# One GpSimd addition of 2048 columns in place of two of 1024, in the softmax sums of an attention kernel

## The chip, the cores and the metric

The kernel runs on one core of a Trainium2 chip. The metric is the device time of one execution in microseconds. The engines of the core are named TensorE (PE in the rows; PEld is its weight load), VectorE (DVE), ScalarE (ACT), GpSimd (POOL) and SyncE (SP, which only issues DMAs here). Each has its own queue of instructions and works through it in order; between the engines only semaphores order the work.

## What is computed

Input x has 16 samples of 384 channels and 32 x 32 = 1024 positions, in fp32. Two layers are added to it, one after the other:

```
x = x + attention(groupnorm(x))      # 12 heads of 32 channels, all 1024 x 1024 pairs
x = x + clustering(groupnorm(x))     # 8 heads of 48, positions in 4 quads of 256

attention:   q, k, v = x Wqkv;  a = softmax(q k^T / sqrt(32));  out = (a v) Wproj + b
clustering:  sim = sigmoid(beta + alpha * cosine(centre, token))   # 16 centres per quad and head
             sim is kept only at the largest centre of each token;
             agg = (sim v + vc) / (sum of sim + 1);  out = (sim^T agg) Wp + b
```

What the change touches is the denominator of the softmax: the sum over all 1024 keys of the weights exp(score - maximum).

## The kernel before

**Windows and steps.** The kernel goes through 16 windows, one per sample, and a tail. In window w the attention of sample w runs and, woven between it, the clustering layer of sample w - 1 and the preparation of sample w + 1. Window 0 ("first") has no clustering layer, windows 1 to 14 are "full", window 15 ("last") prepares nothing, and the tail does the clustering layer of the last sample alone. A window has SPAN = 48 steps: 3 groups of four heads, 2 halves of 512 queries each, 8 blocks of 128 keys each. So one step S handles one block of 128 keys (on the partitions) for 512 queries and four heads (on 4 x 512 = 2048 columns), and eight steps in a row belong to the same output.

**A step.** TensorE computes a score tile 128 x 512 for each of the four heads (`scores`, L718), with the maximum already subtracted through two additional rows of the product. ScalarE takes the exponential of each (`weights`, L891) and writes it into `prob`, a ring of six buffers of 1024 columns, two heads in each; step S uses buffers 2S % 6 and (2S + 1) % 6, so that the ring holds three steps. One step later TensorE multiplies the weights with the values (`weighted_values`, L733). Between the scores TensorE computes score tiles of coming groups a second time for their maxima (`max_tile`, L513), and VectorE reduces each (L974). Those and all other work items go through four PSUM banks in turn: the item i may start only when item i - 4 has been taken by ScalarE or VectorE.

**The sums.** GpSimd adds up the weights over the eight key blocks of a group of steps in `psums` (128 x 2 x 1024, L1270 to L1283). In the second step of eight (S % 8 == 1) it adds the buffers of this step and of the one before; in the six after that it adds this step's buffers to `psums`. It does so in two halves p = 0, 1 of 1024 columns (two heads each): half 0 starts when the second exponential of the step is there (`exp_done` at 4S + 2), half 1 when the fourth is (4S + 4). Each half has a semaphore, `sum_done[p]`. In steps with S % 8 == 1 a half also waits until the denominators of the eight steps before have been computed from `psums` (the item "den": four small matmuls at L631, in steps 9, 17, 25, 33, 41 and 1), because `psums` is written over.

ScalarE waits for `sum_done[h // 2]` ahead of each exponential (L890), for the sum of three steps earlier, as the buffer is then used again; for the buffers of a step with S % 8 == 0 it waits for the sum of the step after it, which is two steps earlier. In 18 steps (`VECTOR_ADDS`: eight of the first window, ten of the last) VectorE adds half 1 instead (L1188), and GpSimd has half 0 alone.

**Other work of GpSimd** comes after a step's sums in its queue: the scaling of an attention output by the reciprocal denominators (L1241, once in eight steps), the reciprocal norms by power -0.5 (L1266, four in a window, for L1118 on VectorE in the next step), and small powers for the normalizations (L1245, L1251, L1257, L1261). `all_done` makes some of these wait for the last `sum_done`.

**VectorE's similarity** (`similarity`, L1134 to L1152) picks the largest centre of each token, four times in a window (once per quad), in two consecutive steps. Its operations are put behind VectorE's other items one by one: least (L1137), is_equal (L1141) and multiply (L1143) in the first step; reciprocal (L1146), reduce (L1148), is_equal (L1150) and multiply (L1152) in the second. L1141, L1143, L1150 and L1152 are tensor_tensor operations of 128 x 256 whose inputs both lie in SBUF. VectorE also adds the projected outputs to the residual (L1130), takes reciprocals of the denominators (L1161) and splits queries and keys in a high and a low part (L986, L987).

Of the kernel before, what the change touches and what calls it, by code (L numbers as in the profile page):

```python
# [48 lines left out]
def attention_work(g, s, kind):  # L49
# [3 lines left out]
    S = 16 * g + s  # L53
    for H, at in enumerate(DEN_AT):
        if at == S and (H < 5 or kind != "first"):
            out.append(("den", H))
    if s == 5:
# [82 lines left out]
def sums(S):  # L140

    return 7 * (S // 8) + S % 8
# [5 lines left out]
def vector_adds(kind, S):  # L148

    return S in VECTOR_ADDS.get(kind, ())  # L150
# [3 lines left out]
def vector_extras(kind):  # L154
    at = [[] for _ in range(SPAN)]
    for H, n in enumerate(DEN_AT):
        if kind == "tail" and H < 5 or kind == "first" and H == 5:
            continue
        for i, later in enumerate((1, 1, 2, 2) if H == 5 else (1, 2, 2, 3) if H == 4 else (1, 2, 3, 4)):
            at[n + later].append(("recip", (H, i)))  # L160
# [98 lines left out]
def conv_kernel(nc, x, qkv_t, proj_t, proj_b, wf_t, bf, wv_t, bv, wp_t, bp, alpha, beta, consts, y):  # L259
    f32, f32r = mybir.dt.float32, mybir.dt.float32r  # L260
    ALU, ACT, AX = mybir.AluOpType, mybir.ActivationFunctionType, mybir.AxisListType
    ctx = ExitStack()
    with ctx:
        def sb(name, shape, dt=f32):
            return ctx.enter_context(nc.sbuf_tensor(name, shape, dt))

        def sem(name):
            return ctx.enter_context(nc.semaphore(name))
# [29 lines left out]
        prob = sb("prob", [P, 6, N])  # L298
        psums = sb("psums", [P, 2, N])
# [49 lines left out]
        exp_done = sem("exp_done")  # L349
        pv_done = sem("pv_done")  # L350
        sum_done = [sem(f"sum_done_{p}") for p in range(2)]
# [3 lines left out]
        work_ready = sem("work_ready")  # L355
# [864 lines left out]
        def _(pool):  # L1220
# [4 lines left out]
            def window(win):  # L1225
# [43 lines left out]

                for S in range(SPAN):  # L1270
                    if S % 8 and win.attends:
                        for p in range(1 if vector_adds(win.kind, S) else 2):
                            pool.wait_ge(exp_done, win.count(192, 4 * S + 2 * p + 2))
                            if S % 8 == 1:
                                if S > 1 or win.second:
                                    H = (S // 8 - 1) % 6
                                    pool.wait_ge(work_ready, win.ready(win.number(("den", H))))
                                so_far = prob[:, (2 * S - 2 + p) % 6, :]
                            else:
                                pool.wait_ge(sum_done[p], win.count(42, sums(S - 1)))  # L1280
                                so_far = psums[:, p, :]
                            nc.gpsimd.tensor_tensor(psums[:, p, :], so_far, prob[:, (2 * S + p) % 6, :],  # L1282
                                                    ALU.add).then_inc(sum_done[p], 1)  # L1283
                    for kind, a in extras[S]:
                        extra(S, kind, a)

            window(Window("first", 0))
            for w in range(1, SAMPLES - 1):
                window(Window("full", w))
            window(Window("last", SAMPLES - 1))  # L1290
            window(Window("tail", SAMPLES))

# [49 lines left out]
```

## Time and profile before

| | |
|---|---|
| median of 3 runs | 4704.81 us (4704.39 to 4705.74) |
| the profiled execution's own time | 4699.63 us |
| its span in the trace | 4697.8 us |
| TensorE busy with matmuls | 4554.6 us (97%) |
| VectorE busy | 3320.6 us (71%) |
| ScalarE busy | 2397.8 us (51%) |
| GpSimd busy | 3489.6 us (74%), 1554 instructions |
| GpSimd's additions of 1024 columns | 1326 instructions, 2680.7 + 454.3 us |
| mean granted clock of TensorE | 0.988 of 2.4 GHz |

The profile is of one execution. Its span reaches from the first to the last instruction. The busy time of an engine is the time in which one of its instructions ran; an instruction of VectorE that is held up after it has begun counts as busy for that time too. A chain of waits is followed back from the last instruction, at each step to what released it, so it names the work that set the end; a wait between two engines is put down to the instruction that came last.

### The profile page before, as it was taken

To read this page: it belongs to the slowest core of one execution; us is meant where nothing else is said; L and a number is where in the kernel's file an instruction comes from. 1 tells how busy PE (TensorE), PEld (TensorE's weight loads), DVE (VectorE), ACT (ScalarE), POOL (GpSimd) and SP (SyncE) were. 2 spreads that over 40 slices of the span, in tenths; PEclk is the share of its full clock that TensorE was granted. 3 is DMA by queue.
4 is the path that set the end of the run, shared out by engine and by line. 5 is a ranking of instruction groups with operands and counts; after the bars stand their busy time and mean duration, and the time that the engine had idled before them with its cause. 6 is when DMAs were issued, how large, how long until landed. Compare 5 with 4: busy or idle time off the path is not lost.

```text
span 4697.8 us, 67830 instructions
## 1 busy us (share of the span) xinstructions
PE 4554.6 (97%) x23129; PEld 2531.7 (54%) x23129; DVE 3320.6 (71%) x5754; ACT 2397.8 (51%) x4887; POOL 3489.6 (74%) x1554
## 2 busy tenths in 40 slices
PE   7999999999999999999999999999999999999997
PEld 3455555555555555555555555555555555555544
DVE  5877677776777667776777776767777677766773
ACT  2545445455554545545455554544545555454552
POOL 2888777777877777777777777877777787777771
PEclk9999999999999999999999999999999999999998
DMA  4221121212212121122211212112121221212100
GB/s 115 52 68 43 53 64 44 68 37 69 55 48 57 41 76 48 45 55 55 65 48 41 70 42 71 41 53 63 45 67 37 68 56 47 57 41 71 31 25 21
DMA packets 132536, 253.03 MB, mean 54 GB/s; under 512 B 37216, under 2 KB 41824, under 8 KB 132192
## 3 DMA queue, kind: packets, MB, share of 16 engines
q1 hardware_dynamic: 132192, 248.69, 20.0%
q8 instruction: 186, 3.05, 0.3%
q14 instruction: 158, 1.29, 0.1%
HBM read 70.81 MB, written 25.17 MB: 20 GB/s over the span
## 4 chain that ended last, share of the span: by engine, by line
PE 79%; DVE 15%; issue 3%; ACT 2%; SPq 1%; POOL 0%; DMA 0%; ACTq 0%; POOLq 0%; DVEq 0%
PE bank L513 13%; PE bank L733 13%; PE bank L718 12%; PE bank L520 11%; PE bank L526 6%; PE bank L667 6%; DVE mx L974 6%; PE bank L653 5%; PE bank L673 3%; PE bank L685 2%; PE bank L678 2%; DVE simm L1141 2%; PE bank L631 1%; DVE rden L1161 1%; DVE simm L1143 1%
## 5 line engine op out<-in xcount | busy, mean ns | idle before, releaser
L1282 POOL TENSOR_TENSOR psums<-psums,prob 128x1024 f32<-128x1024 f32 x1134 | 2680.7, 2387 | 362.2 <-ACT prob L891 346.8
L974 DVE TENSOR_REDUCE mx<-bank 128x1 f32<-128x512 f32 x3072 | 1983.5, 676 | 569.7 <-PE bank L513 544.6
L891 ACT ACTIVATE prob<-bank 128x512 f32<-128x512 f32 x3072 | 1622.1, 603 | 499.4 <-PE bank L718 492.1
L513 PE MATMUL bank<-ks,qs 96*128 96x512 f32 x3072 | 1372.4, 448 | 34.8 <-DVE mx L974 19.5
L718 PE MATMUL bank<-qs,ks 98*128 98x512 f32 x3072 | 1364.3, 445 | 8.5 <-ACT prob L891 6.8
L1282 POOL TENSOR_TENSOR psums<-prob 128x1024 f32<-128x1024 f32 x192 | 454.3, 2386 | 728.1 <-PE bank L631 638.8
L733 PE MATMUL bank<-prob,vt 128*32 128x512 f32 x6144 | 820.1, 606 | 0.0
L513 PEld LDWEIGHTS bank<-ks,qs 96*128 96x128 f32 x3072 | 586.4, 191 | 401.1 <-DVE mx L974 128.9
L718 PEld LDWEIGHTS bank<-qs,ks 98*128 98x128 f32 x3072 | 585.5, 191 | 279.2 <-issue 91.6
L520 PE MATMUL bank<-xn,wqkv 128*128 128x512 f32 x1152 | 550.7, 615 | 4.8 <-ACT xn L777 3.9
L520 PEld LDWEIGHTS bank<-xn,wqkv 128*128 128x128 f32 x1152 | 213.4, 193 | 284.1 <-issue 250.7
L1161 DVE RECIPROCAL rden<-rden 128x128 f32<-128x128 f32 x384 | 361.6, 943 | 6.0 <-ACT rden L827 5.1
L673 PE MATMUL bank<-xn,wf 128*128 128x256 f32 x1152 | 292.9, 392 | 36.1 <-DVE xr L1130 27.0
L526 PE MATMUL bank<-wqkv,xn 128*128 128x256 f32 (+2 forms) x1488 | 310.4, 345 | 8.9 <-DVE mx L974 8.8
L526 PEld LDWEIGHTS bank<-wqkv,xn 128*128 128x128 f32 x1488 | 229.7, 190 | 156.5 <-DVE mx L974 98.3
L667 PE MATMUL bank<-wv,xn 128*128 128x384 f32 x768 | 291.7, 519 | 0.8
L673 PEld LDWEIGHTS bank<-xn,wf 128*128 128x128 f32 x1152 | 212.0, 191 | 122.5 <-DVE xr L1130 40.0
L653 PE MATMUL bank<-ao,wproj 128*128 128x512 f32 x576 | 269.4, 605 | 0.0
L733 PEld LDWEIGHTS bank<-prob,vt 128*32 128x32 f32 x6144 | 121.0, 108 | 252.7 <-ACT prob L891 182.4
L838 ACT ACTIVATE sqt<-bank,cols 128x256 f32<-128x256 f32 x192 | 90.9, 474 | 285.2 <-PE bank L673 285.2
L841 ACT ACTIVATE vt<-bank 128x384 f32<-128x384 f32 x128 | 62.8, 491 | 300.1 <-PE bank L667 299.7
L1266 POOL TENSOR_TENSOR rn<-nsq,cst 128x16 f32<-128x16 f32 x64 | 185.9, 2905 | 39.6 <-DVE nsq L1104 39.5
(114 smaller groups left out, 3469.0 us busy)
## 6 DMA issues: line engine op xcount, KB each, us to landing
ks<-kst SPq DMA_DIRECT2D x576, 128.0 KB, 2.3
qs<-qst SPq DMA_DIRECT2D x1152, 64.0 KB, 2.0
xc<-x SPq DMA_DIRECT2D x75, 512.0 KB, 3.6
xr<-x SPq DMA_DIRECT2D x96, 256.0 KB, 3.2
y<-xr SPq DMA_DIRECT2D x96, 256.0 KB, 2.3
qs<-nmp SPq DMA_DIRECT2D x192, 8.0 KB, 1.9
wqkv<-qkv_t SPq DMA_DIRECT2D x3, 576.0 KB, 8.1
xr<-x SPq DMA_DIRECT2D x3, 512.0 KB, 4.3
```

Source lines behind the costliest of these rows:

```text
L513: return mm(out, qs[0:96, half_buf, h, qt * P:qt * P + P], ks[0:96, buf, h, kh * 512:kh * 512 + 512], start=True, stop=True)
L520: last = mm(out[:, :], wqkv[:, k, w0 + g * P:w0 + g * P + P], xn[:, k, n0:n0 + 512], start=(k == 0), stop=(k == KC - 1))
L526: last = mm(out[:, 0:c1 - c0], xn[:, k, t * P:t * P + P], wqkv[:, k, 2 * C + c0:2 * C + c1], start=(k == 0), stop=(k == KC - 1))
L653: last = mm(out[:, :], wproj[:, k, oc * P:oc * P + P], ao[:, k, half * 512:half * 512 + 512], start=(k == 0), stop=(k == KC - 1))
L667: last = mm(out[:, 0:C], xn1[:, k, hf * P:hf * P + P], wv[:, k, :], start=(k == 0), stop=(k == KC - 1))
L673: last = mm(out[:, 0:QT], wf[:, k, d * P:d * P + P], xn1[:, k, :], start=(k == 0), stop=(k == KC - 1))
L718: mm(score[(4 * S + h) % 3][:, :], ks[0:KROWS, win.ks(g), h, kb * P:kb * P + P], qs[0:KROWS, (2 * g + half) % 3, h, :], start=True, stop=T ...
L733: last = mm(obank[r, :], vt0[:, tkb, tg * P + 32 * h:tg * P + 32 * h + 32], prob[:, (2 * T + h // 2) % 6, (h % 2) * 512:(h % 2) * 512 + 51 ...
L891: nc.scalar.activation(prob[:, (2 * S + h // 2) % 6, (h % 2) * 512:(h % 2) * 512 + 512], score[(4 * S + h) % 3][:, :], ACT.Exp, scale=SCAL ...
L974: return v.tensor_reduce(mx[:, half, i, m % 2:m % 2 + 1], out[:, :], AX.X, ALU.max)
L1161: ins = v.reciprocal(r, r)
L1282: nc.gpsimd.tensor_tensor(psums[:, p, :], so_far, prob[:, (2 * S + p) % 6, :], ALU.add).then_inc(sum_done[p], 1)
```

## The change

GpSimd's two additions of a step become one of 128 x 2 x 1024 = 2048 columns, over both halves of `psums` and two neighbouring buffers of `prob`. It waits for the fourth exponential of the step (where VectorE adds half 1: for the second, and it covers half 0 alone, as before). It waits for the `sum_done` of both halves of the step before. When it is done it counts up `sum_done[0]`; GpSimd then waits for that very count and counts up `sum_done[1]` from its queue.

```diff
                 for S in range(SPAN):
                     if S % 8 and win.attends:
-                        for p in range(1 if vector_adds(win.kind, S) else 2):
-                            pool.wait_ge(exp_done, win.count(192, 4 * S + 2 * p + 2))
-                            if S % 8 == 1:
-                                if S > 1 or win.second:
-                                    H = (S // 8 - 1) % 6
-                                    pool.wait_ge(work_ready, win.ready(win.number(("den", H))))
-                                so_far = prob[:, (2 * S - 2 + p) % 6, :]
-                            else:
+                        pairs = 1 if vector_adds(win.kind, S) else 2
+                        pool.wait_ge(exp_done, win.count(192, 4 * S + 2 * pairs))
+                        if S % 8 == 1:
+                            if S > 1 or win.second:
+                                H = (S // 8 - 1) % 6
+                                pool.wait_ge(work_ready, win.ready(win.number(("den", H))))
+                            so_far = prob[:, (2 * S - 2) % 6:(2 * S - 2) % 6 + pairs, :]
+                        else:
+                            for p in range(pairs):
                                 pool.wait_ge(sum_done[p], win.count(42, sums(S - 1)))
-                                so_far = psums[:, p, :]
-                            nc.gpsimd.tensor_tensor(psums[:, p, :], so_far, prob[:, (2 * S + p) % 6, :],
-                                                    ALU.add).then_inc(sum_done[p], 1)
+                            so_far = psums[:, 0:pairs, :]
+                        ins = nc.gpsimd.tensor_tensor(psums[:, 0:pairs, :], so_far,
+                                                      prob[:, (2 * S) % 6:(2 * S) % 6 + pairs, :], ALU.add)
+                        ins.then_inc(sum_done[0], 1)
+                        if pairs == 2:
+                            pool.wait_ge(sum_done[0], win.count(42, sums(S)))
+                            pool.sem_inc(sum_done[1], 1)
                     for kind, a in extras[S]:
                         extra(S, kind, a)
```

## Rows read from the trace of the kernel before

**Rows 1.** The page's chain that ended last: share of the span by line.

```profile
PE bank L513 13%; PE bank L733 13%; PE bank L718 12%; PE bank L520 11%; PE bank L526 6%; PE bank L667 6%; DVE mx L974 6%; PE bank L653 5%; PE bank L673 3%; PE bank L685 2%; PE bank L678 2%; DVE simm L1141 2%; PE bank L631 1%; DVE rden L1161 1%; DVE simm L1143 1%
```

**Rows 2.** Waits: who waited for whom: us in total, times, longest us.

```profile
ACT prob L891 <- POOL psums L1282: 0.7, 2, 0.6
...
DVE ch_a L1118 <- POOL rn L1266: 9.2, 3, 3.1
```

**Rows 3.** The page's groups on GpSimd: busy us, mean ns, idle before, releasers.

```profile
L1282 POOL TENSOR_TENSOR psums<-psums,prob 128x1024 f32<-128x1024 f32 x1134 | 2680.7, 2387 | 362.2 <-ACT prob L891 346.8 <-DVE psums L1188 9.8
...
L1241 POOL TENSOR_TENSOR ao<-ao,rden 128x512 f32<-128x512 f32 x96 | 123.8, 1289 | 9.3 <-DVE rden L1161 9.3
```

**Rows 4.** The same groups on VectorE: operations with two inputs in SBUF.

```profile
L1141 DVE TENSOR_TENSOR simm<-ch_a,least 128x256 f32<-128x256 f32 x64 | 82.0, 1281 | 0.2
...
L1152 DVE TENSOR_TENSOR simm<-simm,share 128x256 f32<-128x256 f32 x64 | 71.2, 1112 | 0.2
...
L1143 DVE TENSOR_TENSOR simm<-simm,cst 128x256 f32<-128x256 f32 x64 | 66.0, 1031 | 0.2
...
L1188 DVE TENSOR_TENSOR psums<-psums,prob 128x1024 f32<-128x1024 f32 x18 | 49.2, 2735 | 3.9 <-ACT prob L891 3.8
L1150 DVE TENSOR_TENSOR simm<-simm,mw 128x256 f32<-128x256 f32 x64 | 47.1, 736 | 0.2
```

**Rows 5.** One line's instructions, L1141: duration ns shortest, median, longest.

```profile
L1141 DVE TENSOR_TENSOR simm<-ch_a,least x64: 424/1053/2833, 429.1 to 4683.3; 128x256 f32<-128x256 f32 x64
```

**Rows 6.** Chain of waits from 2434 to 2448 us, share by line.

```profile
by line: DVE mx L974 39.7%; issue 13.7%; DVE simm L1152 12.9%; DVE simm L1143 12.7%; DVE simm L1150 9.8%; DVE simm L1141 7.5%; DVE least L1137 2.4%; DVE mw L1148 2.1%; DVE nmp L981 2.0%; DVE share L1146 1.7%; DVE nmp L980 1.4%
```

**Rows 7.** Timeline, first set: start us, length us, engine, line [idle before].

```profile
2435.74 7.41 POOL L1282 TENSOR_TENSOR psums<-psums,prob 128x1024 f32<-128x1024 f32 x3 [0.30 <-ACT prob L891]
...
2437.35 1.05 DVE L1141 TENSOR_TENSOR simm<-ch_a,least 128x256 f32<-128x256 f32 x1
...
2439.04 1.85 DVE L1143 TENSOR_TENSOR simm<-simm,cst 128x256 f32<-128x256 f32 x1
...
2443.11 1.26 POOL L1241 TENSOR_TENSOR ao<-ao,rden 128x512 f32<-128x512 f32 x1
...
2443.30 1.36 DVE L1150 TENSOR_TENSOR simm<-simm,mw 128x256 f32<-128x256 f32 x1
...
2444.33 0.61 ACT L891 ACTIVATE prob<-bank 128x512 f32<-128x512 f32 x1
...
2445.30 1.89 DVE L1152 TENSOR_TENSOR simm<-simm,share 128x256 f32<-128x256 f32 x1
```

**Rows 8.** Timeline, second set of the same window.

```profile
2474.77 2.06 ACT L891 ACTIVATE prob<-bank 128x512 f32<-128x512 f32 x4
...
2478.57 2.54 DVE L1141 TENSOR_TENSOR simm<-ch_a,least 128x256 f32<-128x256 f32 x1
...
2484.41 2.06 ACT L891 ACTIVATE prob<-bank 128x512 f32<-128x512 f32 x4
...
2487.31 0.90 DVE L1150 TENSOR_TENSOR simm<-simm,mw 128x256 f32<-128x256 f32 x1
...
2488.77 1.94 DVE L1152 TENSOR_TENSOR simm<-simm,share 128x256 f32<-128x256 f32 x1
```

**Rows 9.** Timeline, third set of the same window.

```profile
2514.13 2.07 ACT L891 ACTIVATE prob<-bank 128x512 f32<-128x512 f32 x4 [0.83 <-PE bank L718]
...
2517.43 1.23 DVE L1141 TENSOR_TENSOR simm<-ch_a,least 128x256 f32<-128x256 f32 x1
...
2519.49 1.67 DVE L1143 TENSOR_TENSOR simm<-simm,cst 128x256 f32<-128x256 f32 x1
...
2522.70 1.58 ACT L891 ACTIVATE prob<-bank 128x512 f32<-128x512 f32 x3 [0.16 <-PE bank L718]
...
2525.64 0.42 DVE L1150 TENSOR_TENSOR simm<-simm,mw 128x256 f32<-128x256 f32 x1
...
2528.18 0.69 DVE L987 TENSOR_TENSOR qst<-bank,qst 128x512 fp32r<-128x512 f32 x1 [2.12 <-ACT qst L816]
```

## The prediction

> **What bounds the kernel now.** I read the chain of waits first. It names the work that ended last: here it is TensorE's lines almost throughout, but VectorE stands in it with L974, the maxima, 6%, and with two lines of the similarity, L1141 2% and L1143 1% [rows 1]. GpSimd has no line of weight there. The waits between engines say the same from the other side: ScalarE's exponentials, whose buffers GpSimd frees, waited 0.7 us in all for it, and VectorE waited 9.2 us for GpSimd's reciprocal norms [rows 2]. So GpSimd's own speed is not what is paid for.
>
> Then the groups of instructions. An addition of 1024 columns takes 2387 ns, here 1134 times (the first sums of the groups of eight steps, 192 more, have a row of their own that isn't needed); the scaling of 512 columns takes 1289 ns [rows 3]. On VectorE I looked at operations whose inputs both lie in SBUF. The four 128x256 ones of the similarity, 64 times each, take 1281, 1031, 736 and 1112 ns in the mean, though they are the same size [rows 4]; the shortest L1141 takes 424 ns, its median 1053, the longest 2833 [rows 5]. 2833 - 424 = 2409 ns is one GpSimd addition. The excess over 424 ns is 64 x (857 + 607 + 312 + 688) ns = 158 us. The timeline shows where it comes from: GpSimd's scaling runs from 2443.11 to 2444.37, and L1150, begun at 2443.30, runs 1.36 us until 2444.66, 0.29 us longer [rows 7]. So a VectorE operation of this kind that meets a running GpSimd operation ends 0.28 us behind its end; one that meets none takes 0.42 us (L1150 at 2525.64) [rows 9]. The Trainium skill (SBUF — State Buffer, Who interferes with whom) gives this rule: a VectorE instruction with two SBUF inputs contends with a GpSimd instruction that reads SBUF, whichever comes first holds the shared port for its whole length, and the other is blocked fully. By that rule too, what counts is the length of one GpSimd instruction; the trace agrees, with 2409 ns as the longest wait.
>
> These waits are partly on the path: in the 14 us of the first set of a window, all four similarity lines stand in the chain, 43% of it together [rows 6].
>
> **The change, part by part.** (a) Duration. From 512 to 1024 columns an operation grows by 2387 - 1289 = 1098 ns; one of 2048 should take 2387 + 2 x 1098 = 4583 ns, against 4774 for two [rows 3]. Bounds: 4.4 us, if a second half gained more than the first, and 4.8, if nothing is saved. I take 4.58, the straight line through the nearest two rows. Less GpSimd busy time is worth nothing by itself: nobody waits for it. In a sentence by itself: the Trainium skill (GPSIMD Engine Reference, Elementwise — side-by-side cycle accounting) has 4497 ns for an fp32 addition of 2048 columns; by it every blocked operation below would end 0.09 us sooner and the sum be some 4 us lower.
>
> (b) Start. The merged operation waits for the step's fourth exponential, where the first half waited for the second one. Four of them run in 2.06 us [rows 8], so it starts about 1.0 us later and ends 1.0 - 0.2 = 0.8 us later where GpSimd was idle. The first half's sum comes 1.0 + 2.2 = 3.2 us later. ScalarE asks for it three steps later, for the first step of a group two (steps stand 8 to 10 us apart in [rows 8, 9]); at 0.7 us waited so far I cost it at 0, with 0 to +10 us for the range. Queued behind the wait on GpSimd are scalings, powers and norms; VectorE waits for the norms, 3 times so far [rows 2], and 0.8 us on each of some of 64 is at most 20 us; I take 0. The denominators on TensorE come more than a step after the last sum of their group: 0.
>
> (c) The new wait on its own semaphore and the increment of the second: GpSimd can't start the next operation under the end of the last. No row shows this very wait; the 0.2 us that merging saves and the wait are of one size, and GpSimd stood idle for 362 us before these additions [rows 3], so I take 0, and for the range the bounds of (b).
>
> (d) The port. This is the part that counts. I go through one full window, with four sets of four operations. What they wait there agrees with the means of all windows: L1143 1.43 + 1.25 = 2.7 us against 64 x 0.607 / 15 = 2.6, L1152 1.47 + 1.52 = 3.0 against 64 x 0.688 / 15 = 2.9 [rows 4, 7 to 9]. So the windows repeat.
>
> Set 1 [rows 7]. The step's second half started at 2435.74, just behind the fourth exponential, so the merged operation runs there from 2435.74 to 2440.32. L1141, begun 2437.35, ends at 2440.60, not 2438.40: +2.20. The next pair has its exponentials already, so its merged operation holds the port from 2440.63 to 2445.21; L1143 comes at 2439.04 + 2.20 and ends at 2445.49, not 2440.89: +4.60. Now TensorE is starved, and the fourth exponential after it (ended 2444.94) moves to 2449.5; GpSimd does the scaling and runs dry. L1150 comes at 2447.90, finds the port free and takes 0.42: +3.66; L1152 at 2448.96 likewise: it ends at 2449.38, not 2447.19. Net **+2.2 us**, all on the path by [rows 6].
>
> Set 2 [rows 8]. Exponentials end at 2476.83; merged 2476.91 to 2481.49; L1141 ends 2481.77, not 2481.11: +0.66. The next ones end at 2486.47 + 0.66; merged 2487.21 to 2491.79; L1150 comes at 2487.97 and ends 2492.07, not 2488.21: +3.86. L1152 comes at 2492.63, free: it ends 2493.05, not 2490.71: +2.34. TensorE has the chain here, with a little slack: I take **+1.9**, from 0.66 (all later hidden) to 2.34.
>
> Set 3 [rows 9]. Exponentials end at 2516.20; merged 2516.28 to 2520.86; L1141 +2.48. L1143 comes at 2521.97, free: it ends 2522.39, not 2521.16: +1.23. The next exponentials end at 2524.28 + 1.23; merged 2525.59 to 2530.17; L1150 ends 2530.45, not 2526.06: +4.39. VectorE was idle 2.12 us before L987, so that starts at 2530.47, not 2528.18: +2.3. I take **+2.1**, from 1.2 to 2.3.
>
> Set 4 is left with 0.1 us of waiting: L1141's 64 x 0.857 / 15 = 3.66 us a window less 0.63, 2.12 and 0.81 in the other sets. Its blocked operation comes just ahead of an addition's end; it can at most pay one half more, 2.2 us, once, and only TensorE's slack decides: **+0.2**, from 0 to 2.2.
>
> Sum: 2.2 + 1.9 + 2.1 + 0.2 = 6.4 us per window, in 14 full windows 90 us. The last window has ten steps whose second half VectorE adds, so that GpSimd's operations stay short there: +3. Those 18 additions of VectorE (L1188) take 2735 ns, with two SBUF inputs too [rows 4]; a full block by 4.58 us neighbours could add up to 2.2 us to each: 0 to 40 us, I take +4, as in such a step GpSimd's own addition stays at 2.39 us. The first window has no similarity, and the tail no additions. Total **+97 us**. On the profiled execution's 4699.6 us that is 4796.6; the median of the runs lies 5.2 us above it, so **4802 us**.
>
> **The rivals.** *The port keeps every peak.* If GpSimd didn't run dry inside a set, because its backlog is longer than I think, or ScalarE were late too, the peaks would stay: 4.6 + 3.9 + 4.4 + 1.1 = 14 us per window, +196, 4900 us. For it: in set 1 GpSimd does three halves without a pause. Against: its additions depend on exponentials that the same blocked VectorE holds up.
>
> *The waits are absorbed.* Two operations of a set behind one GpSimd operation pay once, not twice, as in set 3; if TensorE's work covers sets 2 and 3 and only set 1 half counts, it is 0 to 2.5 us per window: 0 to +35, 4723 in the middle. For it: TensorE has most of the chain [rows 1].
>
> *Faster: the port is free when VectorE comes.* The merged operation starts only behind the fourth exponential, so the port is free up to then. What now lies on the path is 4.5 us in set 1, 2.1 in set 2 (L1141), 2.1 in set 3 per window, 8.7 x 14 = 122 us. It decides whether L1141 comes before the fourth exponential's end plus 0.08 us. Now it comes 1.6, 1.7 and 1.2 us behind [rows 7 to 9]; if the schedule settles with half of them ahead, it is -60: 4645 us. Against: the order of L1141 and the exponentials in a step is given by the same maxima, and 1.2 us is more than what shifts them.
>
> *The change doesn't do what it says*, in that 2048 columns cost as two instructions with a turn at the port between them. Then sets stay as they are, and it is 4700 to 4715; it is in the second rival's chance.
>
> **How the numbers follow.** Forecast 0.60 (4740 to 4860), the peaks kept 0.12 (4860 to 4930), absorbed 0.18 (0.08 of it within 0.2%, which is 9.4 us and about what a measurement can tell from no change; 0.10 slower), faster 0.10. So faster 0.10, same 0.08, slower 0.82. The range 4712 to 4890 holds the forecast, the slower part of the third and most of the peaks: 0.8.
>
> **What would show each step.** L1282 should be 558 + 96 instructions or so of about 4.58 us beside single ones of 2.39; L1141's longest near 0.42 + 4.6 us, its mean above 2 us; L1150 longer in sets 2 and 3, L1152 shorter; the excess of the four lines well over 158 us; ScalarE's wait for GpSimd still near nothing. Similarity lines of VectorE should have more of the chain. If ScalarE or TensorE wait for sums instead, (b) was wrong; if the excess grows and the time doesn't, the path was; if L1141's longest stays at 2.8 us, the port is given up between halves.

## The result and the profile after

| | before | changed |
|---|---|---|
| median | 4705.05 us (4704.39 to 4705.74) | 4910.86 us (4908.4 to 4912.14) |
| ratio | | 1.0437 (95%: 1.0419 to 1.0455) |
| profiled execution, its span | 4699.63, 4697.8 us | 4911.15, 4909.3 us |
| TensorE busy, idle in that span | 4554.6, 143.2 us | 4616.7, 292.6 us |
| mean granted clock of TensorE | 0.988 | 0.976 |

The change makes the kernel 206 us slower. The forecast had the sign, the wait for the port and +97 us; the time lies 21 us above its range. GpSimd itself got lighter: 3387.7 us busy in place of 3489.6. TensorE ran the same 23129 matmuls; of the 211 us by which the span grew, 149 are time in which it was idle and 62 are time in which its matmuls ran longer. (The ends of matmuls are modelled in the trace, so the split is near, not exact. The mean granted clocks give the same size as an estimate: 0.024 x 4909 less 0.012 x 4698 is 61 us of full clock not granted.)

The page of the changed kernel, its chain of waits by engine and by line (the second line answers to [rows 1]):

```profile
PE 71%; DVE 21%; issue 3%; POOL 2%; ACT 2%; SPq 1%; DMA 0%; ACTq 0%; POOLq 0%; DVEq 0%
PE bank L513 12%; PE bank L733 12%; PE bank L718 10%; PE bank L520 8%; DVE mx L974 6%; PE bank L667 6%; PE bank L526 5%; PE bank L653 5%; DVE simm L1141 3%; PE bank L673 3%; DVE simm L1150 3%; PE bank L685 2%; PE bank L678 2%; DVE simm L1152 2%; POOL psums L1283 1%
```

VectorE's share of the chain, 15% before, is now 21%. L1150 and L1152, which had no place in [rows 1], now stand there with 3% and 2%. GpSimd's own addition has 1%. The groups of instructions, GpSimd first and then VectorE (busy us, mean ns, idle time before), which answer to [rows 3] and [rows 4]:

```profile
L1283 POOL TENSOR_TENSOR psums<-psums,prob 128x2048 f32<-128x2048 f32 x558 | 2537.4, 4547 | 677.3 <-ACT prob L891 623.8 <-POOLq L1288 27.9 <-DVE psums L1188 23.1
L1283 POOL TENSOR_TENSOR psums<-prob 128x2048 f32<-128x2048 f32 x96 | 438.0, 4562 | 672.0 <-PE bank L631 515.7 <-ACT prob L891 144.5 <-PE bank L513 11.8
```

```profile
L1141 DVE TENSOR_TENSOR simm<-ch_a,least 128x256 f32<-128x256 f32 x64 | 174.0, 2719 | 0.2
L1152 DVE TENSOR_TENSOR simm<-simm,share 128x256 f32<-128x256 f32 x64 | 140.8, 2199 | 0.2
L1150 DVE TENSOR_TENSOR simm<-simm,mw 128x256 f32<-128x256 f32 x64 | 134.3, 2099 | 0.2
L1143 DVE TENSOR_TENSOR simm<-simm,cst 128x256 f32<-128x256 f32 x64 | 84.9, 1326 | 0.2
...
L1188 DVE TENSOR_TENSOR psums<-psums,prob 128x1024 f32<-128x1024 f32 x18 | 31.8, 1769 | 7.6 <-POOLq L1288 7.5
```

One addition of 2048 columns takes 4547 ns, 227 less than two of 1024. (The Trainium skill, GPSIMD Engine Reference, Elementwise — side-by-side cycle accounting, has 4497 ns for this addition; the measured one is 1% longer.) The four similarity operations went from 266 to 534 us: L1141 from 1281 to 2719 ns, L1150 from 736 to 2099. The additions of VectorE (L1188) went the other way, from 2735 to 1769 ns. The waits between engines, answering to [rows 2]:

```profile
ACT prob L891 <- POOL psums L1283: 7.0, 5, 2.1
```

ScalarE waited 7.0 us for sums in the whole kernel, and VectorE waited 9.2 us for the norms, as before. So the later sums are not what costs the time.

**One window.** The same window as in [rows 7 to 9], now some 100 us later. The timeline of its first set (start us, length us, engine, line):

```profile
2536.98 4.56 POOL L1283 TENSOR_TENSOR psums<-psums,prob 128x2048 f32<-128x2048 f32 x1 [0.53 <-ACT prob L891]
...
2538.61 3.21 DVE L1141 TENSOR_TENSOR simm<-ch_a,least 128x256 f32<-128x256 f32 x1
...
2541.80 4.53 POOL L1283 TENSOR_TENSOR psums<-psums,prob 128x2048 f32<-128x2048 f32 x1 [0.27 <-POOLq L1288]
...
2542.47 4.15 DVE L1143 TENSOR_TENSOR simm<-simm,cst 128x256 f32<-128x256 f32 x1
...
2548.65 0.60 ACT L891 ACTIVATE prob<-bank 128x512 f32<-128x512 f32 x1 [2.79 <-PE bank L718]
2549.02 0.41 DVE L1150 TENSOR_TENSOR simm<-simm,mw 128x256 f32<-128x256 f32 x1
2549.33 4.50 POOL L1283 TENSOR_TENSOR psums<-psums,prob 128x2048 f32<-128x2048 f32 x1 [1.49 <-ACT prob L891]
...
2550.08 4.04 DVE L1152 TENSOR_TENSOR simm<-simm,share 128x256 f32<-128x256 f32 x1
```

L1141 begins 1.6 us into the addition of step 21 and ends 0.28 us behind it (2541.82 against 2541.54). L1143 meets the addition of step 22: 4.15 us. L1150 finds the port free: 0.41. So far the forecast's durations (3.25, 4.25 and 0.42 us) hold to 0.1 us. Then the step's fourth exponential runs from 2548.65 to 2549.25, the addition starts at 2549.33, and L1152, begun 0.75 us behind that, takes 4.04 us. The forecast had L1152 first.

The second and third set:

```profile
2584.66 3.14 DVE L1141 TENSOR_TENSOR simm<-ch_a,least 128x256 f32<-128x256 f32 x1
...
2594.01 4.03 DVE L1150 TENSOR_TENSOR simm<-simm,mw 128x256 f32<-128x256 f32 x1
...
2598.59 0.40 DVE L1152 TENSOR_TENSOR simm<-simm,share 128x256 f32<-128x256 f32 x1
```

```profile
2625.63 3.79 DVE L1141 TENSOR_TENSOR simm<-ch_a,least 128x256 f32<-128x256 f32 x1
...
2635.63 4.03 DVE L1150 TENSOR_TENSOR simm<-simm,mw 128x256 f32<-128x256 f32 x1
```

L1143 takes 0.41 us in both, between the lines shown. Here the forecast's L1141, L1143, L1150 and, in the second set, L1152 are met as well: it said 3.20, 0.42, 4.10, 0.42 us for the second and 3.71, 0.42, 3.58 for the third, of which only the last is off by more than 0.1 us. The fourth set, in the changed kernel and in the one before:

```profile
2665.03 1.60 DVE L1141 TENSOR_TENSOR simm<-ch_a,least 128x256 f32<-128x256 f32 x1
...
2672.20 4.55 POOL L1283 TENSOR_TENSOR psums<-prob 128x2048 f32<-128x2048 f32 x1 [5.84 <-PE bank L631]
...
2672.33 4.70 DVE L1152 TENSOR_TENSOR simm<-simm,share 128x256 f32<-128x256 f32 x1
```

```profile
2560.86 0.42 DVE L1152 TENSOR_TENSOR simm<-simm,share 128x256 f32<-128x256 f32 x1
2560.91 2.56 POOL L1282 TENSOR_TENSOR psums<-prob 128x1024 f32<-128x1024 f32 x1 [6.93 <-PE bank L631]
```

Before, L1152 began 0.05 us ahead of GpSimd's addition, took its 0.42 us, and GpSimd waited. Now it comes 0.13 us behind, and takes 4.70. An operation that had won the port by 0.05 us had no wait in the trace of before, and so no term in the sum.

**TensorE and its clock.** The timeline of VectorE and GpSimd doesn't show what their waits do to TensorE. Busy time of the engines in stretches of the first set; PEclk is the share of TensorE's full clock that was granted. First the changed kernel:

```profile
core 0: us, PE busy (x) PEld busy (x) DVE busy (x) ACT busy (x) POOL busy (x), PEclk, DMA share, GB/s
...
2542.40:2546.60 4.20, 1.20 (x4) 0.68 (x4) 4.20 (x2) 3.41 (x7) 3.96 (x2) 1.00 0.00 0
2546.60:2550.60 4.00, 3.20 (x11) 0.89 (x12) 3.90 (x9) 0.60 (x1) 2.51 (x2) 0.52 0.00 0
2550.60:2553.40 2.80, 2.80 (x7) 2.26 (x8) 2.80 (x1) 0.02 (x1) 2.80 (x1) 0.50 0.00 0
```

Then the kernel before, in its first set:

```profile
2442.00:2446.00 4.00, 4.00 (x21) 2.44 (x21) 3.93 (x7) 3.78 (x9) 4.00 (x3) 1.00 0.00 0
```

While L1143 waits, TensorE has 1.20 us of work in 4.2 us, since no PSUM bank is handed back: its next L513 waits 3.60 us for the L974 that stands behind L1143 on VectorE. Behind that the granted clock is 0.52 and 0.50: 1.2 in place of 2.4 GHz. Before, with waits of half the length, TensorE was busy all through and the clock stayed at 1.00. The chain of waits of the changed kernel behind L1143 (start us, us, what):

```profile
2548.62 1.87 PE bank L733 x8
2550.48 2.86 PE bank L673 x6
...
2555.40 1.00 PE bank L733 x8
```

The eight matmuls of L733 take 1.87 us on the chain, and 1.00 in the next step at full clock; the six of L673 take 2.86, against 1.30 to 1.56 on the chain of the kernel before. L1150 and L1152 are not on this part of the chain: L1152's 4.04 us lie beside TensorE's slow matmuls.

How much of the set is idle time and how much is the clock shows in the stretch from its L1141 to the L1141 of the second set. First a window of before in which the clock was full throughout this stretch, then the changed kernel:

```profile
1576.68:1616.18 39.50, 39.34 (x216) 22.74 (x212) 27.69 (x43) 23.08 (x47) 31.31 (x15) 1.00 0.13 34
2538.61:2584.66 46.05, 42.04 (x216) 24.04 (x212) 33.45 (x43) 23.32 (x47) 31.45 (x9) 0.93 0.11 30
```

The 216 matmuls are the same. The stretch grew by 6.55 us: TensorE is idle for 4.01 us in place of 0.16, which makes 3.85, and its matmuls run 2.70 us longer. TensorE had next to no idle time here before. So, by these rows, there was nothing for the now shorter wait of L1150 to give back, at whatever clock.

**Where 206 us are.** From one set's L1141 to the next the window of before has 41.22, 38.86 and 36.33 us (2437.35, 2478.57, 2517.43 in [rows 7 to 9], and 2553.76), and then 170.54 to the next window's; the changed one has 46.05, 41.0 and 39.4, and 173.97. The two starts a window later:

```profile
2724.30 1.05 DVE L1141 TENSOR_TENSOR simm<-ch_a,least 128x256 f32<-128x256 f32 x1
```

```profile
2839.00 3.23 DVE L1141 TENSOR_TENSOR simm<-ch_a,least 128x256 f32<-128x256 f32 x1
```

Together +13.4 us a window (300.39 against 286.95), and 14 x 13.4 = 188 of the 211 us by which the span grew. Most of the other 23 lie in the last window: from its first L1141 to the tail's it takes 205.51 us in place of 185.92; they were not taken apart. By sets it is 4.8 + 2.1 + 3.1 + 3.4. One correction: both kernels have one short stretch of half clock in most windows that does not come from the longer waits. In this window of before it falls behind the first set, in the changed one ahead of it:

```profile
2451.00:2455.50 4.50, 4.50 (x9) 1.96 (x9) 0.17 (x1) 0.00 (x0) 0.00 (x0) 0.62 0.35 85
```

```profile
2516.00:2519.00 3.00, 3.00 (x7) 1.49 (x6) 1.26 (x3) 0.00 (x0) 2.20 (x1) 0.51 0.14 33
```

TensorE was not starved ahead of either: it had 2.84 us of work in the 3.00 us before 2451 in the kernel before, and 4.00 in 4.00 before 2516 in the changed one. Windows of before that have this stretch in the same place as the changed kernel differ from it by 6.5 us in the first set and 1.7 in the fourth (39.50 and 172.22 us in window 5 of before, 46.05 and 173.97 in window 8 of the changed kernel). So per window: **6.5, 2.1, 3.1 and 1.7 us**, where the forecast had 2.2, 1.9, 2.1 and 0.2. In the last three nearly all of it is idle time of TensorE: 1.7, 2.8 and 1.5 us, by the busy times of the same stretches.

### The profile page after: what moved, and what is told of

The parts are those of the page before. It is cut to its first block, busy times and chain, and to the rows that moved or that the text cites. A ratio compares the mean times of both kernels' runs of the same rounds, so it can differ in the third digit from the quotient of the medians.

```text
span 4909.3 us, 67207 instructions
## 1 busy us (share of the span) xinstructions
PE 4616.7 (94%) x23129; PEld 2553.6 (52%) x23129; DVE 3566.8 (73%) x5754; ACT 2410.0 (49%) x4887; POOL 3387.7 (69%) x900
## 4 chain that ended last, share of the span: by engine, by line
PE 71%; DVE 21%; issue 3%; POOL 2%; ACT 2%; SPq 1%; DMA 0%; ACTq 0%; POOLq 0%; DVEq 0%
PE bank L513 12%; PE bank L733 12%; PE bank L718 10%; PE bank L520 8%; DVE mx L974 6%; PE bank L667 6%; PE bank L526 5%; PE bank L653 5%; DVE simm L1141 3%; PE bank L673 3%; DVE simm L1150 3%; PE bank L685 2%; PE bank L678 2%; DVE simm L1152 2%; POOL psums L1283 1%
## 5 line engine op out<-in xcount | busy, mean ns | idle before, releaser
L1283 POOL TENSOR_TENSOR psums<-psums,prob 128x2048 f32<-128x2048 f32 (+1 forms) x576 | 2583.6, 4485 | 692.6 <-ACT prob L891 637.5
L974 DVE TENSOR_REDUCE mx<-bank 128x1 f32<-128x512 f32 x3072 | 1981.4, 675 | 581.7 <-PE bank L513 556.8
L513 PE MATMUL bank<-ks,qs 96*128 96x512 f32 x3072 | 1390.6, 454 | 134.8 <-DVE mx L974 100.0
L1283 POOL TENSOR_TENSOR psums<-prob 128x2048 f32<-128x2048 f32 x96 | 438.0, 4562 | 672.0 <-PE bank L631 515.7
L513 PEld LDWEIGHTS bank<-ks,qs 96*128 96x128 f32 x3072 | 592.3, 193 | 528.5 <-DVE mx L974 224.3
L733 PE MATMUL bank<-prob,vt 128*32 128x512 f32 x6144 | 833.9, 615 | 0.0
L673 PE MATMUL bank<-xn,wf 128*128 128x256 f32 x1152 | 311.1, 410 | 76.4 <-DVE xr L1130 70.9
L673 PEld LDWEIGHTS bank<-xn,wf 128*128 128x128 f32 x1152 | 222.9, 201 | 177.2 <-DVE xr L1130 82.1
L733 PEld LDWEIGHTS bank<-prob,vt 128*32 128x32 f32 x6144 | 121.6, 108 | 263.3 <-ACT prob L891 175.8
```

The source lines that it names most:

```text
L513: return mm(out, qs[0:96, half_buf, h, qt * P:qt * P + P], ks[0:96, buf, h, kh * 512:kh * 512 + 512], start=True, stop=True)
L673: last = mm(out[:, 0:QT], wf[:, k, d * P:d * P + P], xn1[:, k, :], start=(k == 0), stop=(k == KC - 1))
L733: last = mm(obank[r, :], vt0[:, tkb, tg * P + 32 * h:tg * P + 32 * h + 32], prob[:, (2 * T + h // 2) % 6, (h % 2) * 512:(h % 2) * 512 + 51 ...
L974: return v.tensor_reduce(mx[:, half, i, m % 2:m % 2 + 1], out[:, :], AX.X, ALU.max)
L1283: ins = nc.gpsimd.tensor_tensor(psums[:, 0:pairs, :], so_far, prob[:, (2 * S) % 6:(2 * S) % 6 + pairs, :], ALU.add)
```

## The experiments

Each kernel ran on the same chip as runs of the kernel before, whose median was 4701 to 4705 us; the ratios are against those.

**1. Halves, but late.** It separates the length of one operation from everything else that the change does.

```diff
-                        ins = nc.gpsimd.tensor_tensor(psums[:, 0:pairs, :], so_far,
-                                                      prob[:, (2 * S) % 6:(2 * S) % 6 + pairs, :], ALU.add)
+                        for p in range(pairs):
+                            ins = nc.gpsimd.tensor_tensor(psums[:, p, :], so_far[:, p, :],
+                                                          prob[:, (2 * S) % 6 + p, :], ALU.add)
```

> Two additions of 1024 columns as before, but both behind the fourth exponential, and with the changed kernel's signalling: one count behind the second addition, a wait of GpSimd on its own semaphore, then the second count. Only the length of one operation differs from the changed kernel. Theory (VectorE is blocked for the length of one GpSimd operation): near the kernel before, 4705 to 4760 us; the longest L1141 stays near 2.8 us. Rival (the later start, the later sums and GpSimd's own wait cost the time): near the changed kernel, 4880 to 4920 us.

Measured: 4707.06 us, ratio 1.0005 (0.9996 to 1.0014). The longest L1141 fell from 3787 ns in the changed kernel to 2169, less than one half's length:

```profile
L1141 DVE TENSOR_TENSOR simm<-ch_a,least x64: 424/1081/2169, 435.4 to 4688.8; 128x256 f32<-128x256 f32 x64
```

Taken together, the later start, the later sums and GpSimd's wait on itself cost nothing that can be measured. All the loss hangs on one operation being 4.55 us long in place of two of 2.38. The later start does move things, though: the four similarity operations take 351.5 us here in place of 266.3 before, and the time is the same. So the sum of the waits at the port is no measure of the time; what counts is whether TensorE runs out of work (154.9 us idle here, 143.2 before, 292.6 in the changed kernel) and at what clock it works.

**2. and 3. Nothing to block.** The four similarity operations are replaced by reductions with one input, in the kernel before and in the changed one. Of the edit only L1141's line is shown:

```diff
-                        link(v.tensor_tensor(hmview(simm), hmview(ch_a), over_centres(least), ALU.is_equal))
+                        link(v.tensor_reduce(mw[:, :], hmview(ch_a), AX.X, ALU.min))
```

> The kernel before, with the similarity's four operations of two SBUF inputs (L1141, L1143, L1150, L1152) replaced by reductions of the same 128x256 with one input, which take about as long when nothing blocks them (404 against 424 ns). The similarity is not computed. Theory: L1141 and L1143 had 3% of the chain, 0.42 us each aside; the time falls by 60 to 120 us to 4585 to 4645 us, and none of the four is longer than 0.45 us. Rival: within 20 us of 4705.

> The changed kernel with the same replacement; the similarity is not computed. Theory: with nothing to block, merging costs next to nothing: within 15 us of the run with halves and one input. Rival (later start, later sums, own wait): 150 to 200 us above that run. A third possibility, that half of it is the clock alone and has nothing to do with the similarity, would leave 50 to 100 us.

Measured: 4637.95 us (0.9856, 0.984 to 0.9872) with halves, 4636.71 us (0.9846, 0.9823 to 0.987) merged. One of the four groups of the merged one, the others are alike (406 to 409 ns):

```profile
L1144 DVE TENSOR_REDUCE mw<-ch_a 128x16 f32<-128x256 f32 x64 | 26.2, 409 | 0.2
```

With nothing to block, merging costs nothing: all 206 us go through these four lines, the clock's part included. And without them the kernel before is 67 us faster, so its waits cost nearly that already (a reduction is 15 ns shorter than an unblocked similarity operation, at most 4 us in all). Of that, 40 us are idle time of TensorE: 102.8 us in place of 143.2.

**4. Merged everywhere but beside the sets.**

```diff
+                        if S not in (21, 22, 23, 27, 28, 29, 33, 34, 35, 39, 41, 42):
...
+                        else:
...
```

In this cut, under the condition stands the addition of the changed kernel, under "else" the two of the kernel before.

> GpSimd's additions are merged in all steps but 21 to 23, 27 to 29, 33 to 35, 39, 41 and 42, where VectorE's similarity runs beside them; 30 of 42 pairs in a window stay merged. Theory: within 25 us of the kernel before (4705 us). Rival (a price of every merged addition): 30/42 of the 206 us, some 4850 us.

Measured: 4668.42 us, ratio 0.9925 (0.9911 to 0.994). Not only is the loss gone; the kernel is 36 us faster than before, 12 us below what was expected at least. The four similarity operations take longer than before in sum, 290 us against 266; TensorE is idle 12 us less and its matmuls take 18 us less, at a mean granted clock of 0.991. One place where it gains is the second set's first step. There L1141 now begins 0.13 us ahead of the second half's addition, as the timeline shows:

```profile
1612.56 0.46 DVE L1141 TENSOR_TENSOR simm<-ch_a,least 128x256 f32<-128x256 f32 x1
1612.69 2.54 POOL L1301 TENSOR_TENSOR psums<-psums,prob 128x1024 f32<-128x1024 f32 x1
```

In the kernel before it began 0.09 us behind (2478.57 in [rows 8]) and waited for all of it:

```profile
2478.48 2.35 POOL L1282 TENSOR_TENSOR psums<-psums,prob 128x1024 f32<-128x1024 f32 x1
```

L1141 is 2.1 us shorter, and from it to the third set's L1141 it takes 37.43 us in place of 38.86 in [rows 8, 9], 1.4 us a window or 20 of the 36 us. The rest was not taken apart. It is a meeting of two schedules, not a saving of GpSimd's.

**5. The converse.** The same condition with `S in`.

> The converse of merging outside the sets: the addition is merged only in steps 21 to 23, 27 to 29, 33 to 35, 39, 41 and 42, 12 of a window's 42. Theory: nearly the whole loss is here, 4870 to 4920 us. Rival (a price of every merged addition): 12/42 of 206 us, 4764 us.

Measured: 4854.8 us, ratio 1.0311 (1.0294 to 1.0328). 12 of 42 steps bring 150 us, 2.5 times what a price per addition would give, but 15 us less than I expected at least. Step 38 is a pair of halves here, so the fourth set's L1141 isn't late and L1152 begins 0.06 us ahead of the addition again: that set costs nothing (1.7 x 14 = 24 us). The two parts do not add up: merging outside the sets alone brought 36 us, merging inside them alone costs 150, and both together cost 206. Of the 56 us between this kernel and the changed one, 28 are matmuls that run longer and 27 idle time of TensorE (busy 4588.3, idle 265.4 us here); beyond the fourth set's 24 they were not taken apart.

**6. The first set alone.** The same with `S in (21, 22, 23)`.

> The kernel before with the addition merged in steps 21, 22 and 23 alone, beside the first of the four similarity sets. Step by step the changed kernel loses 6.5 us per full window there, 14 times: 91 us. Theory: 4780 to 4810 us. The forecast's own figure for this set, 2.2 us, would give 4736 us.

Measured: 4795.07 us, ratio 1.0188 (1.0172 to 1.0203): +90 us, 6.4 per full window. The forecast's 2.2 us for this set would have given +31. Against before, TensorE is idle 55 us more (198.4 us) and its matmuls take 40 us more (4595.1 us).

**7. and 8. Which wait of it.** With `S in (21, 22)`, and with `S == 23`.

> The kernel before with the addition merged in steps 21 and 22 alone: L1141 and L1143 of the first set meet merged additions, L1152 meets one of 1024 columns again. If the loss of the first set (90 us with all three steps merged) is in the first two waits and the half clock that TensorE is granted after them, most of it stays: 4770 to 4795 us, with the granted clock at half in step 23. If it is in the third wait of 3.6 us, which the forecast did not have: 4720 to 4750 us.

> The kernel before with the addition merged in step 23 alone: L1152 then comes 0.3 us behind its start and waits some 4.3 us in place of 1.47. Theory: plus 2.9 us per window on the path, 14 times, and no fall of the clock beyond that of before: 4735 to 4755 us. Rival (the starved TensorE is granted half the clock here too): 4760 to 4790 us.

Measured: 4793.16 us (1.019, 1.0175 to 1.0205) and 4773.17 us (1.0146, 1.0131 to 1.0161). The third wait is worth nothing: without it, the time is 4793 in place of 4795 us, and TensorE is idle and busy nearly as long as with it (195.7 and 4594.8 us). The first two make it all. With step 23 alone L1152 waits 4.14 us, 2.7 more than before, 38 us in 14 windows; measured are 72. The rival of that run was right, and the theory, which had no fall of the clock, was not. Its stretches (as above):

```profile
1614.00:1618.00 4.00, 1.61 (x27) 0.86 (x27) 4.00 (x5) 0.57 (x1) 1.45 (x1) 1.00 0.02 4
1618.00:1622.00 4.00, 3.84 (x15) 3.29 (x15) 1.29 (x5) 0.39 (x1) 0.00 (x0) 0.54 0.34 84
1622.00:1626.00 4.00, 4.00 (x7) 1.64 (x6) 0.00 (x0) 0.17 (x1) 0.00 (x0) 0.60 0.45 111
```

TensorE has 1.61 us of work in 4, then a clock of 0.54 and 0.60. One wait of 4.14 us did it here, and the rest of the loss is as large again (72 - 38 = 34 us, 2.4 per window). TensorE's own times agree: idle 33 us more than before (176.6 us), and 41 us more for the same matmuls (4596.0 us). The losses of 7 and 8 (92 and 72) don't add up to that of 6 (90): while TensorE works through its backlog at half clock, VectorE's later wait starves it of nothing.

**9. Shorter operations.** Each half as two additions of 512 columns.

```diff
-                            nc.gpsimd.tensor_tensor(psums[:, p, :], so_far, prob[:, (2 * S + p) % 6, :],
-                                                    ALU.add).then_inc(sum_done[p], 1)
+                            for c in (slice(0, 512), slice(512, 1024)):
+                                ins = nc.gpsimd.tensor_tensor(psums[:, p, c], so_far[:, c], prob[:, (2 * S + p) % 6, c], ALU.add)
+                            ins.then_inc(sum_done[p], 1)
```

> Four additions of 512 columns in a step (1.29 us each, one count behind each second one), starts as before. Theory: no wait for the port is longer than about 1.6 us; of the 67 us that the waits cost the kernel before, some half goes: 4650 to 4700 us, though GpSimd is busy 0.4 us longer per step. Rival (GpSimd's own load and latency decide): 4710 us or more.

Measured: 4697.57 us, ratio 0.9986 (0.9977 to 0.9996), at the upper end of the theory's 4650 to 4700. One of its premises fell: a wait can be longer than one operation. L1141 of its second set, and the four additions of a step beside it:

```profile
2489.95 4.97 POOL L1283 TENSOR_TENSOR psums<-psums,prob 128x512 f32<-128x512 f32 x4
...
2491.50 3.69 DVE L1141 TENSOR_TENSOR simm<-ch_a,least 128x256 f32<-128x256 f32 x1
```

The additions follow one another every 1.24 us until 2494.92, and L1141, begun at 2491.50, ends at 2495.19. It was passed over at two boundaries, at 2492.4 and 2493.7.

**10. 1536 + 512 columns.** The changed kernel with its addition split in two unequal ones.

```diff
-                        ins = nc.gpsimd.tensor_tensor(psums[:, 0:pairs, :], so_far,
-                                                      prob[:, (2 * S) % 6:(2 * S) % 6 + pairs, :], ALU.add)
+                        flat = lambda ap: ap.rearrange("p a n -> p (a n)")
+                        for c in (slice(0, 1536), slice(1536, 2048)) if pairs == 2 else (slice(0, 1024),):
+                            ins = nc.gpsimd.tensor_tensor(flat(psums[:, 0:pairs, :])[:, c], flat(so_far)[:, c],
+                                                          flat(prob[:, (2 * S) % 6:(2 * S) % 6 + pairs, :])[:, c], ALU.add)
```

> The changed kernel with its 2048 columns split in 1536 and 512 behind the same starts and waits. The longest operation is 191 + 1536 x 2.145 = 3.49 us. Theory: between the two kernels, 4760 to 4860 us, the longest L1141 near 3.9 us. Rival (the start and signalling): as the changed kernel, 4880 to 4920 us.

Measured: 4711.38 us, ratio 1.0012 (1.0003 to 1.0022): a miss by 49 us below the theory's range. The longest L1141 is 3133 ns, against 2833 before, where 3.9 us was expected; the length of the longest operation isn't the measure. Its first set:

```profile
2440.39 2.15 DVE L1141 TENSOR_TENSOR simm<-ch_a,least 128x256 f32<-128x256 f32 x1
...
2443.18 0.77 DVE L1143 TENSOR_TENSOR simm<-simm,cst 128x256 f32<-128x256 f32 x1
...
2446.35 1.35 DVE L1150 TENSOR_TENSOR simm<-simm,mw 128x256 f32<-128x256 f32 x1
...
2448.34 0.78 DVE L1152 TENSOR_TENSOR simm<-simm,share 128x256 f32<-128x256 f32 x1
```

L1141 waits out the long operation, and what L1143 then meets is the short one: 1.73 + 0.35 + 0.93 + 0.36 = 3.4 us of waiting, against 4.5 with halves and 10.1 merged. So in this set it matters as much what the *second* similarity operation meets as what the first does. No slow stretch came behind it: the mean granted clock of the run was 0.992. Over the whole kernel the waits are longer than before (the four operations take 323.6 us in place of 266.3) and TensorE is idle 30 us more (173.4 us), while its matmuls take 22 us less (4532.5 us); the two nearly cancel.

**11. Both together.** Merged outside the sets, quarters in them (the condition of 4 with the additions of 9).

> Merged additions outside the sets (that kernel took 4668 us), four of 512 columns in steps 21 to 23, 27 to 29, 33 to 35, 39, 41 and 42. Theory: the waits left in the sets shrink further; between 4638 us, the time without any, and 4668: 4645 to 4665 us. Rival: the gain of merging outside was the order in which additions and similarity happen to meet, and the new order is no better: 4665 to 4700 us.

Measured: 4642.26 us, ratio 0.9872 (0.9855 to 0.9888): it beats both kernels, lies 3 us below the theory's range, and is 4 us from the time without any such wait (4638). The longest and the shortest of the similarity's groups there, 741 and 601 ns against 2719 and 1326 in the changed kernel:

```profile
L1150 DVE TENSOR_TENSOR simm<-simm,mw 128x256 f32<-128x256 f32 x64 | 47.5, 741 | 0.2
...
L1152 DVE TENSOR_TENSOR simm<-simm,share 128x256 f32<-128x256 f32 x64 | 38.5, 601 | 0.2
```

**12. Quarters in the sets, halves outside.**

> Four additions of 512 columns in steps 21 to 23, 27 to 29, 33 to 35, 39, 41 and 42, two of 1024 as before in all others. With merged additions in the others it was 4642 us, with four of 512 everywhere 4698. If the short operations beside the similarity make the gain: 4635 to 4665 us. If it needs the merged ones outside as well, which set the phase in which the sets are met: 4670 to 4705 us.

Measured: 4677.98 us, ratio 0.9948 (0.9931 to 0.9965): within the second case's range, so part of the gain of 11 needs the merged additions outside. Short operations in the sets bring 27 us, and merging outside another 36, as in 4. The second part depends on the order in which the two schedules meet; that it would survive another change of this kernel was not tried.

## Why the forecast was right in kind and too low

- **(a) Duration: right.** 4583 ns forecast, 4547 and 4562 measured.
- **(b) Later start and later sums at no cost: right in sum.** Shown by experiment 1, in which the similarity nevertheless waits 85 us longer than before; ScalarE's wait went from 0.7 to 7.0 us in the changed kernel.
- **(c) GpSimd's wait on itself: right**, by the same run.
- **(d) A VectorE operation with two SBUF inputs is held for one long GpSimd operation: right**, shown by experiments 1 to 3. That the longest wait before, 2409 ns, is the length of one addition was a coincidence, though: it was the end of one addition and the whole of the next, as the last section shows. Sets 2 and 3 were forecast with 1.9 and 2.1 us and cost 2.1 and 3.1; their single operations were met to 0.1 us but for one (3.58 for 4.03).
- **(d), set 1: the step that failed.** "Net +2.2 us" counted that the peak of +4.6 us behind L1143 would be given back in part, since GpSimd runs dry and L1150 and L1152 go free. L1150 did go free. The time was not given back: the set cost 6.5 us, 60 us more in 14 windows. Two things were wrong in it. First, in this set TensorE had been idle for 0.16 us only, so the shorter wait behind the peak had no idle time of TensorE to take away; its idle time grew by 3.85 us. The chain's 43% for the four lines [rows 6] had been read as time that TensorE gets back when they shorten. Second, TensorE, with 1.20 us of work in 4.2, was granted 1.2 GHz behind that stretch, and the same matmuls took 2.70 us longer. I had the starvation in my working and looked for its effect on GpSimd alone, never on TensorE's own backlog or clock. That the starved stretch is what brought the half clock is what experiments 6 to 8 point to, in which the set has both; in 1 and 10 it has neither (TensorE idle for 0.6 and 0.0 us in it, granted clock 1.00). But a kernel that starves TensorE with its clock held up was not tried. That L1152 also went from free to 4.04 us was a second miss in the same set, without a price (experiment 7).
- **(d), set 4: missed.** +0.2 forecast, 1.7 measured. Only the wait that was there got a term; L1152, which had won the port by 0.05 us, got none. That is 21 us in 14 windows.
- **L1188: wrong sign.** +4 us and up to +40 in the range; it got shorter. The first and last window and the tail hold 23 us in all, where the forecast had 7 for them, 3 of it for the last window, which alone grew by 20.
- **The rivals.** "The port keeps every peak" named 4900 us, close to the time, but for another reason: it had GpSimd never running dry, and peaks kept in sets 2 and 3 as well. There they were not. Only set 1's stayed, as idle time of TensorE and slow matmuls. That the rival's time is close is luck. "Absorbed" and "faster" did not come, though experiment 4 shows that the third rival's idea, a schedule that settles with the port free when VectorE comes, does exist in this kernel where nothing long stands beside the sets: it is part of the 36 us there.
- **The range** ended at 4890, short of the 4900 us of the forecast's own rival, and the time lies 21 us above it.

The forecast's 97 us with what each term missed, set by set, and the ends: 97 + 14 x (4.3 + 0.2 + 1.0 + 1.5) + 16 = 211 us, the growth of the span.

## What to carry to other kernels

Look for VectorE operations with two inputs in SBUF before making GpSimd's operations longer, even if GpSimd is far from the path: where they meet, their durations spread over a multiple of the shortest one. Most of them wait for the rest of the GpSimd operation that they meet, and some for the next one too. In this kernel it paid to cut GpSimd's work finely where such operations stand beside it and to leave it coarse elsewhere. Then ask what each new wait does to TensorE: whether TensorE has idle time there, or loses what the wait takes. Waiting time summed over VectorE does not tell it, as experiments 1, 4 and 10 show. And when a new wait starves TensorE for some microseconds, allow for a stretch of half clock behind it: in experiment 8 the matmuls lost as much by it as TensorE lost by idling.

## What the runs showed of the hardware that was not expected

- **Half clock after one starved stretch.** In the changed kernel and in experiment 8 TensorE, with 1.20 us of work in 4.2 and 1.61 in 4, was next granted 0.50 to 0.60 of its clock. Mean granted clock: 0.976 changed, 0.988 before, 0.992 in experiment 11. A starved stretch is not the only thing that can stand ahead of it: the short slow stretch of the kernel before came behind 2.84 us of work in 3.00. And in the changed kernel's second and third set TensorE was idle for 3.6 and 3.5 us, spread over two waits each, and the granted clock stayed at 1.00.
- **A blocked VectorE operation can be passed over.** In experiment 9 L1141 waited 3.27 us beside additions of 1.3 us that followed one another. The Trainium skill (SBUF — State Buffer, Summary: rules for kernel authors) says that, where a VectorE operation has two SBUF inputs and the GpSimd one reads SBUF, the second one to issue is fully blocked until the first finishes. By that alone L1141 would have come in at the next boundary, 0.9 us after its start; the trace shows it blocked through two more additions. It happens with additions of 1024 columns too. In the kernel before, the longest L1141 began at 4200.04, some 0.3 us ahead of the end of the first of these two additions, and ended 0.28 us behind the second:

```profile
4197.93 4.66 POOL L1282 TENSOR_TENSOR psums<-psums,prob 128x1024 f32<-128x1024 f32 x2
4200.04 2.83 DVE L1141 TENSOR_TENSOR simm<-ch_a,least 128x256 f32<-128x256 f32 x1
```

Other operations got in at such a boundary, as L1143 at 2439.04 in [rows 7]. What decides between the two was not found. In the changed kernel no similarity operation waited longer than one addition.

- **The order at the port turns on some hundredths of a microsecond** (L1152 0.05 us ahead: 0.42 us; 0.13 behind: 4.70 us; L1141 in experiment 4 likewise), and a periodic kernel repeats the outcome in each window.
